# Fused cross-attention and 64-expert layer on one core: second batch's q and k products before the first scores, stand-in rounds and token products placed elsewhere

## What was changed

The start: iteration 1 is run as "front" (only what makes q and k of batch 1) and then as "back" (the rest, which is the scores of batch 0) on PE and DVE. The constants' block and its wait come after "back". In iteration 0 the x of batch 0 is copied ahead of its context, which has its own bank, and the remainder of k has its own buffer. A first activation comes ahead of ACT's wait for the biases. The end: the 16 stand-in rounds are put into iterations 5 and 30 to 34, the second-norm transposes and the gates of iteration 33 come later, the token products of the last batch are placed between the count and the gates' product, the counts of `warm` differ, the transpose of the stand-ins comes ahead of the last iteration, and `row_tiles` (44 products) is replaced by `warm(30)`.

```diff
 PE
-            DRAIN = ({}, {3: 3, 6: 6, 8: 6, 10: 6, 13: 20, 15: 6}, {10: 12, 13: 8}, {})
+            DRAIN = ({}, {3: 3, 6: 6, 8: 6, 10: 6, 13: 34, 15: 6}, {10: 28, 13: 18}, {})
...
-            def iteration(pair, odd):
+            def iteration(pair, odd, part="all"):
                 nxt = batch(pair, odd, -1)
                 b0, b1_, b2_, b3, b4, b5 = (batch(pair, odd, lag) for lag in range(6))
+                if part == "front":
+                    nxt, b1_, b2_, b3, b4, b5 = (NONE,) * 6
+                fresh = b0.valid and part != "back"
...
-                    if drain == 0:
-                        warm(2)
-                    elif isinstance(b0.n, int) and b0.n == 1:
-                        warm(2, st_ps[1])
+                    if part == "front":
+                        warm({0: 36, 4: 12, 6: 10}.get(s, 0), st_ps[1])
+                    elif part == "back":
+                        warm(3, st_ps[1])
...
+                    if s == 1 and drain == 1:
+                        gates_of(b4)
-                    if s == 0 and b0.valid:
-                        if b0.first:
-                            warm(8)
+                    if s == 0 and fresh:
                         wait(pe, xn_s, b0.n * NT + NT)
-                        wait(pe, cT_s, b0.n * 2 + 2)
+                        if not b0.first:
+                            wait(pe, cT_s, b0.n * 2 + 2)
...
-                    if s == 13 and b3.valid:
+                    if s == (15 if drain == 0 else 13) and b3.valid:
                         wait(pe, rx_s, b3.n * NT + NT)
...
-                    if s == 15 and b3.valid:
-                        wait(pe, x2T_s, b3.n + 1)
...
+                    if s == 15 and b3.valid and drain != 0:
+                        gates_of(b3)
...
             ramp_up(iteration, FIRST, 1)
+            iteration(0, 1, "front")
+            iteration(0, 1, "back")
             pe.wait_ge(const_in, N_CONST * DMA)
...
-            warm(30)
-            ramp_up(iteration, 1, 2)
+            warm(10, st_ps[1])
             pe.wait_ge(const_a, 2)
...
-            ramp_down(iteration)
-            mm(tab_all, zeros[:], zeros[:], start=False, stop=True, skip_group_check=True).then_inc(tab_p, 1)
+            ramp_down(iteration, end=LAST)
             pe.wait_ge(neg2_s, NB * 2)
             pe.wait_ge(borrowed_s, 1)
             tr(wa_ps[:, 0, 0:E], borrowed[:], ident[0:E, 0:E]).then_inc(borrowed_p, 1)
+            ramp_down(iteration, first=LAST)
+            mm(tab_all, zeros[:], zeros[:], start=False, stop=True, skip_group_check=True).then_inc(tab_p, 1)
...
-            row_tiles()
+            warm(30)
 ACT
+                        if b0.first:
+                            context(b0)
...
-                    if s == 14 and nxt.valid:
...
+                    if s == 14 and nxt.valid and not nxt.first:
+                        context(nxt)
+            act.wait_ge(pool_c, 2)
+            nc.scalar.activation(expl[:, 0, 0:1], ones[:, 0:1], ACT.Copy)
             act.wait_ge(bias_in, 4 * DMA)
             ramp_up(iteration, FIRST, 1)
-            act.wait_ge(pool_c, 2)
 DVE
-            ROUNDS = {(0, 5): (0,), (0, 7): (1,), (0, 11): (2,), (0, 12): (3,), (0, 14): (4,), (0, 15): (5,),
-                      (1, 5): (6,), (1, 6): (7,), (1, 7): (8, 9), (1, 13): (10, 11), (1, 14): (12, 13, 14), (1, 15): (15,)}
+            ROUNDS = {(5, 3): (0,), (5, 10): (1,), (30, 3): (2,), (30, 10): (3,), (31, 3): (4,), (31, 10): (5,),
+                      (32, 4): (6,), (32, 7): (7,), (32, 12): (8,), (33, 5): (9,), (33, 7): (10,), (33, 11): (11,),
+                      (33, 13): (12,), (34, 14): (13, 14, 15)}
...
-                        rest(k1_s, kb, k_parts, K_ORDER, kr_s, qp_s, b0.n * 2 + 2, k_bank(b0))
+                        rest(k1_s, kb, k_parts, K_ORDER, kr_s, qp_s, 0 if b0.first else b0.n * 2 + 2, k_bank(b0), k_left(b0))
...
             ramp_up(iteration, 0, 1)
+            iteration(0, 1, "front")
...
+            iteration(0, 1, "back")
             dve.wait_ge(const_in, N_CONST * DMA)
 POOL
+                    if s == 7 and last:
...
+                        token_ones(b4, 0, 0)
...
+                        g.tensor_tensor(count[p][:, 1, :], count[p][:, 0, :], hots[:, 0, :], ALU.add).then_inc(count_s, 1)
+                        settle(pool)
+                        token_ones(b4, 0, 1)
...
+                        token_ones(b4, 1, 0)
+                        token_ones(b4, 1, 1)
-                    if s == 7 and b4.valid:
+                    if s == 7 and b4.valid and not last:
...
             ramp_up(iteration, FIRST, 1)
+            ramp_up(iteration, 1, 3)
             pool.wait_ge(const_d, DVE_CONST + 2)
-            ramp_up(iteration, 1, 2 * LOOP_FROM)
+            ramp_up(iteration, 3, 2 * LOOP_FROM)
```

More of the change, by code:

```diff
@@ L89, in batch @@
     return Batch(pair + (odd - lag) // 2, (odd - lag) % 2)
+NONE = Batch(-5, 0)
 def wait(engine, semaphore, value):
@@ L108, in steady, with ramp_down @@
         iteration(pair, 1)
-def ramp_down(iteration):
-    for i in range(2 * LOOP_TO, LAST + 1):
+def ramp_down(iteration, first=2 * LOOP_TO, end=LAST + 1):
+    for i in range(first, end):
         iteration(i // 2, i % 2)
@@ L307, in k_bank, with k_left @@
             return wd_ps if b.first else wa_ps
+        def k_left(b):
+            return xr[1] if b.first else left
         block = stack.enter_context(nc.Block())
@@ L528, in values, with gates_of @@
                     last.then_inc(av_p, 1)
+                def gates_of(b):
+                    wait(pe, x2T_s, b.n + 1)
+                    for t in range(NT):
+                        for c in range(NK):
+                            last = mm(wd_ps[:, 0, t * E:(t + 1) * E], turned[:, t, c], gw[:, c, :],
+                                      start=(c == 0), stop=(c == NK - 1))
+                    last.then_inc(logit_p, 1)
                 def max_rows(b, hf):
@@ L577, in iteration @@
                         last.then_inc(xT_p, 1)
-                    if s == 4 and b0.valid:
+                    if s == 4 and fresh:
                         if b0.first:
@@ L593, in iteration @@
                         last.then_inc(attT_p, 1)
-                    if s == 6 and b0.valid:
+                    if s == 6 and fresh:
                         wait(pe, cT_s, b0.n * 2 + 2)
@@ L616, in iteration @@
                             for t in range(NT):
-                                last = tr(wa_ps[:, c, t * P:(t + 1) * P], cb[nxt.parity][:, t, c * P:(c + 1) * P], ident[:])
+                                last = tr(k_bank(nxt)[:, c, t * P:(t + 1) * P], cb[nxt.parity][:, t, c * P:(c + 1) * P], ident[:])
                         last.then_inc(cT_p, 1)
@@ L813, in first_part, with context @@
                                              bias=bias[:, half:half + 1]).then_inc(done, 1)
+                def context(b):
+                    wait(act, cT_p, b.n + 1)
+                    wait(act, v_p, b.n - 1)
+                    copy(c_parts[b.parity][:, 0], k_bank(b)[:], cT_s)
+                    wait(act, cp_s, b.n)
+                    copy(cT[:], k_bank(b)[:], cT_s)
                 for s in range(NH):
@@ L857, in iteration @@
                         copy(v_ones[b1_.parity][:, :, :, 0:HD], wa_ps[:].rearrange("p t (h d) -> p t h d", d=HD), v_s)
-                    if s == 13 and b3.valid:
+                    if s == (15 if b1_.ended else 13) and b3.valid:
                         wait(act, x2T_p, b3.n + 1)
@@ L902, in _, with iteration @@
             v = nc.vector
-            ROUNDS = {(0, 5): (0,), (0, 7): (1,), (0, 11): (2,), (0, 12): (3,), (0, 14): (4,), (0, 15): (5,),
-                      (1, 5): (6,), (1, 6): (7,), (1, 7): (8, 9), (1, 13): (10, 11), (1, 14): (12, 13, 14), (1, 15): (15,)}
-            def iteration(pair, odd):
+            ROUNDS = {(5, 3): (0,), (5, 10): (1,), (30, 3): (2,), (30, 10): (3,), (31, 3): (4,), (31, 10): (5,),
+                      (32, 4): (6,), (32, 7): (7,), (32, 12): (8,), (33, 5): (9,), (33, 7): (10,), (33, 11): (11,),
+                      (33, 13): (12,), (34, 14): (13, 14, 15)}
+            def iteration(pair, odd, part="all"):
                 nxt = batch(pair, odd, -1)
                 b0, b1_, b2_, b3, b4 = (batch(pair, odd, lag) for lag in range(5))
+                if part == "front":
+                    nxt, b1_, b2_, b3, b4 = (NONE,) * 5
+                fresh = b0.valid and part != "back"
                 def neg_second(b, hf):
@@ L919, in neg_second, with rest @@
                                            ALU.subtract).then_inc(neg2_s, 1)
-                def rest(first, bias, parts, order, done, before, count, bank=wa_ps):
+                def rest(first, bias, parts, order, done, before, count, bank=wa_ps, left=left):
                     wait(dve, first, b0.n * 2 + 2)
@@ L938, in iteration @@
                 for s in range(NH):
-                    if isinstance(b1_.n, int) and b1_.n >= NB:
```

(53 more changed lines are left out.)

## The program it belongs to

```python
x = x + attention(layernorm(x), ctx)        # q = xn @ q_w + q_b; k, v = ctx @ kv_w + kv_b; softmax; proj
xn = layernorm(x)
logits = xf @ gate_w + gate_b                # xf: 8192 x 256, 64 experts
top_l, top_i = top_k(logits, 3); gates = softmax(top_l)
pos = (cumsum(oh, axis=0) * oh).sum(-1) - 1  # place of a token in its expert, oh the one-hots of top_i
buf = zeros(64, 128, 256).at[fe, pos].set(xf[tok], mode='drop')
h = gelu(einsum('ecd,edh->ech', buf, w1) + b1)
y = einsum('ech,ehd->ecd', h, w2) + b2
out = x + zeros.at[tok].add(y[fe, min(pos, 127)] * fg * (pos < 128))
```

## Baseline

| | before |
|---|---|
| median of three runs | 1288.77 us (1288.77 to 1289.12) |
| the profiled execution, its own time | 1285.79 us |
| its span in the profile | 1284.1 us |
| PE busy | 1229.4 us, 96% |
| DVE busy | 767.6 us, 60% |
| DVE maxima of the scores (L946) | 512 of 682 ns |
| attention, from the start to the first expert's transposes | 0 to 802.9 us |
| experts | 802.9 us to the end |
| 200 to 700 us: PE busy, DVE busy | 492.04 us, 454.84 us |

### Its profile

How to read it: one execution, slowest core, us unless ns; L and a number is a source line. 1 busy time by engine, 2 the same in 40 slices (tenths; PEclk the granted TensorE clock), 3 DMA queues, 4 the chain that set the end, 5 groups by cost and what they waited for, 6 DMA issues and landing times. The chain is left out here.

```text
span 1284.1 us, 34810 instructions
## 1 busy us (share of the span) xinstructions
PE 1229.4 (96%) x10418; PEld 1020.6 (79%) x10418; DVE 767.6 (60%) x2413; ACT 669.9 (52%) x1572; POOL 668.3 (52%) x1041
## 2 busy tenths in 40 slices
PE   7789999999999999999999996999999999999997
PEld 5567767777777777777777765899999999999996
DVE  3578988989899898989989886112112112111111
ACT  4367667776777767677677661332322323323322
POOL 4346666676766667676666644333433433433322
PEclk8899999999999999999999998999999999999999
DMA  6456556665656666565665556999999999999992
GB/s 170 121 138 170 158 156 174 164 174 152 178 158 170 174 164 175 151 178 156 170 174 147 155 161 185 261 307 325 319 333 325 329 334 331 324 323 327 320 297 54
DMA packets 402903, 275.58 MB, mean 215 GB/s; under 512 B 25953, under 2 KB 388193, under 8 KB 402849
## 3 DMA queue, kind: packets, MB, share of 16 engines
q1 hardware_dynamic: 390560, 256.01, 70.5%
q0 software_dynamic: 12288, 18.88, 6.5%
HBM read 221.88 MB, written 52.43 MB: 214 GB/s over the span
## 5 line engine op out<-in xcount | busy, mean ns | idle before, releaser
L946 DVE TENSOR_REDUCE mx<-sm_ps 128x2 f32<-128x512 f32 x512 | 340.3, 682 | 48.4 <-PE sm_ps L502 46.5
L821 ACT ACTIVATE prob<-st_ps 128x512 f32<-128x512 f32 x512 | 296.7, 595 | 52.2 <-PE st_ps L512 44.2
L1316 POOL DMA_INDIRECT out<-prob,idx x64 | 101.9, 1591 | 252.3 <-DVE prob L1154 210.3
L502 PE MATMUL sm_ps<-k_stack,q_stack 96*128 96x256 bf16 x1024 | 199.8, 276 | 15.3 <-DMA k_stack<-k_dram 9.2
L512 PE MATMUL st_ps<-q_stack,k_stack 98*128 98x256 bf16 x1024 | 197.6, 274 | 1.5 <-DMA q_stack<-neg 1.5
L889 ACT ACTIVATE prob<-st_ps,b1c 128x128 f32<-128x128 f32 x256 | 73.0, 368 | 159.2 <-PE st_ps L737 159.2
L889 ACT ACTIVATE prob<-sm_ps,b1c 128x128 f32<-128x128 f32 x256 | 72.9, 368 | 157.6 <-PE sm_ps L737 157.6
L525 PE MATMUL av_ps<-prob,v_ones 128*32 128x256 f32 x2048 | 137.0, 385 | 0.0
L502 PEld LDWEIGHTS sm_ps<-k_stack,q_stack 96*128 96x128 bf16 x1024 | 81.6, 99 | 69.3 <-issue 30.1
L1138 DVE TENSOR_SCALAR pick<-picks 128x128 fp32r (+1 forms) x64 | 14.6, 228 | 196.3 <-PE wd_ps L751 98.7
L737 PEld LDWEIGHTS sm_ps<-prob,w1r 128*128 128x128 f32 x1024 | 119.3, 192 | 2.5 <-DVE prob L1136 0.9
(11 more groups left out here) (192 smaller groups left out, 2231.0 us busy)
## 6 DMA issues: line engine op xcount, KB each, us to landing
w1r<-in_L_ffn_w SPq DMA_DIRECT2D x64, 1024.0 KB, 7.3
w2r<-in_L_ffn_w SPq DMA_DIRECT2D x128, 512.0 KB, 5.9
q_dram<-q_parts SPq DMA_DIRECT2D x32, 384.0 KB, 2.8
k_dram<-k_parts SPq DMA_DIRECT2D x32, 384.0 KB, 3.2
q_stack<-q_dram SPq DMA_DIRECT2D x64, 192.0 KB, 3.5
k_stack<-k_dram SPq DMA_DIRECT2D x64, 192.0 KB, 3.2
rows_dram<-rows SPq DMA_DIRECT2D x32, 320.0 KB, 2.5
xb<-in_x SPq DMA_DIRECT2D x32, 256.0 KB, 3.8
```

The costliest lines, as they stand in the source:

```text
L502: last = mm(sm_ps[h % 2][:, t], q_stack[p][0:ROWS, h, t * P:(t + 1) * P], k_stack[p][0:ROWS, h, :], start=True, stop=True)
L821: nc.scalar.activation(prob[quad % 2][:, s % 4], st_ps[s % 2][:], ACT.Exp, scale=float(HD) ** -0.5).then_inc(prob_s, 1)
L946: v.tensor_reduce(mx[b1_.parity][:, :, s], sm_ps[s % 2][:], AX.X, ALU.max).then_inc(mx_s, 1)
L1316: g.indirect_dma_start(out_rows[:, :], bass.IndirectOffsetOnAxis(ap=idx[r][:], axis=0), y[r % YS], None, compute_op=ALU.add).then_inc(y_ou ...
```

## Timing with the edit

Run time stayed within half a per cent, down by 0.26%.

| | before | after |
|---|---|---|
| median | 1288.84 us, 8 runs (1285.66 to 1292.52) | 1285.11 us, 8 runs (1284.39 to 1285.92) |
| the profiled execution, its own time | 1285.79 us | 1285.92 us |
| its span | 1284.1 us | 1283.6 us |
| first expert's transposes start | 802.85 us | 802.61 us |
| length of a batch in the loop, in this trace | 22.48 us | 22.76 us |

The change takes 0.9974 of the time before, with a 95% interval of 0.9963 to 0.9985: about 3.4 us (0.26% of 1288.84). Timed again beside the kernel before, it had 0.9970 (0.9958 to 0.9982). The forecast was 7.3 us. The two profiled executions lie at opposite ends of what their kernels do (the last row says why, further on), so the traces differ by 0.5 us only.

A forecast was written before the change was run, and what follows sets the result against it. PE was taken to bound the pipeline from about 80 to 750 us and the experts, so only start and drain could give: 3 + 1.5 + 1.8 + 0.8 + 0.7 + 0.5 - 1 = 7.3 us, so 1281.5 us, range 1275 to 1287.

The forecast's parts named there:

- 4.5 from the start: Start: batch 1's scores begin near 49.5 instead of 52.5 us, 3 us, plus 1.5 us from avoiding part of the lower clock.
- 3.8 from the end: Drain: residual add 1.8 us, table's products 0.8, longer warm-ups against clock falls 0.7, row tiles replaced by warm products 0.5.
- 1 us of cost for the DVE rounds: Pipeline: nine stand-in rounds of 0.95 us move into iterations where DVE is 91% busy; 1 us is charged.
- the step that failed: Start: "front" ends at 32 us, batch 0's uninterrupted scores at 45, batch 1's scores start near 49.5 instead of 52.5: 3 us.
- the prediction's premise: Start and drain: PE bounds the stretches between, whose lengths stay, so whatever start and drain give reaches the end whole.
- The clock: Start: PE avoids part of the lower clock (0.62 granted from 50 to 60 us), shortening the second batch's latency by 1.5 us.
- The rival named in the prediction: Start and drain: warm products at twice their time delay batch 0's scores 7 us, drain's gain eaten; about 1292 us; slower 0.07.
- the residual add: Drain: it no longer waits behind two rounds of stand-ins until 780.34 us after the last projection's end at 778.54: 1.8 us.
- the table's products: Drain: token products placed earlier leave DVE's slot one-hots as the table's products' last input, 0.8 us sooner than 796.78 us.
- row tiles against warm products: Drain: row tiles took 4.05 us from 798.80; thirty warm products take 3.2 at full clock: 0.5 us, the gather ending the wait.
- the clock 0.7 and 0.7 at the gates: Drain: longer warm-ups fill the gaps in which the clock fell: 0.7 us.

## Review

### Why the prediction was right in its direction and twice too high in its size

The forecast was 1281.5 us, 7.3 us less: 4.5 from the start, 3.8 from the end, 1 us of cost for the DVE rounds moved into the full pipeline. Measured were 1285.11 us, inside the range of 1275 to 1287 us, but by the ratio 3.4 us less, under half. The direction was right, the start's term was not, and the end gave at least what was forecast for it.

**The main cause.** As timed, the whole gain is made at the end, and the start gives none. With the end's part alone the kernel took 0.9959 of the time before (0.9939 to 0.9978), 5.3 us less (2.8 to 7.8) where 3.8 less 1 was forecast. With the start's part alone it took 1.0009 (0.9994 to 1.0024), a gain of 0.8 us at most where 4.5 was forecast. What holds the start is ACT: its two writes of ones to the k stacks, 7.12 us, stand ahead of the copies of batch 1's x. With these writes moved behind the copies of batch 1's q and k, and nothing else, the complete change went from 0.9974 and 0.9970 to 0.9929 (0.9913 to 0.9945).

**The start: the step that failed.** The prediction said that "front" would end at 32 us, batch 0's scores at 45 and batch 1's scores start near 49.5. The ones were seen there, and seen to come ahead of the copies, but they were to start 5 us sooner and started 3.8 us sooner, and the chain behind them was not added up. It reads: ones until 26.3 us, two copies of x, POOL's remainder until 28.7, q products of 2.90 us where the kernel before took 1.65, k products until 35.3, then on DVE the remainder of k and two memsets of 1.02 us, which the new order puts ahead of the first maximum. That maximum started at 38.13 us, not 32. From there the lengths were well judged: 12 us of maxima (13 forecast) and 4.4 us of constants' block (4), so batch 1's scores started at 54.56 us, 2.1 later than before. Making batch 1's q and k first only pays if they cost the first scores less than they save; here the first maximum was put off by 5.0 us, for a wait of 3.08 us on a DMA. The traces are kinder to the start than the times: the k store of batch 8 comes at 204.6 to 205.8 us in three traces with the complete change and at 207.4 to 207.8 in three without (one of each three with one small DVE operation more a batch). Why 2 to 3 us there don't show in the time of the start alone is open; the prediction's premise that whatever the start gives reaches the end whole was not borne out by it.

**The clock** (1.5 us forecast). The granted clock from 50 to 60 us rose from 0.62 to 1.00, and batch 2's k store turned from 2.1 us late at the scores to 1.9 early. At batch 3's store 0.9 us were left of the lead. From 70 to 80 us the clock was 0.83, and 1.00 in that trace of the kernel before; but of three further traces of the kernel before, two of them with a memset more, two have 0.78 and 0.85 there: the fall occurs without the change too. The rival named in the prediction, stand-ins at half the clock that push batch 0's scores back by 7 us, did show, in the q products and in 10 stand-ins that took 2.36 us from 31.6 us on (1.26 at the full clock), but cost some 2 us.

**The end** (3.8 us forecast). Its four terms came about as forecast: the residual add 1.8 forecast and 1.76 measured, the table's products 0.8 and 0.8, row tiles against warm products 0.5 and 0.6, the clock 0.7 and 0.7 at the gates (granted 0.58 to 0.81 from 790 to 805 us in all five traces without the end's change, 1.00 in all six with it). Missing was 1 us on POOL: in the kernel before, DVE's slot one-hots, behind a round, ran beside the rows' normalisation, which took 2.17 us and now takes 1.18. The stretch from batch 31's k store to the first expert shrank by 4.3 us, in two further pairs of traces by 2.2 and 3.5.

**The rounds** (1 us of cost forecast). Batches 30 and 31 took 46.98 us instead of 45.84 between k stores: 1.1 us; in the second pair of traces 46.73 and 45.04, or 1.7. About right.

**What was not foreseen and seems to cancel out.** In the loop, whose instructions the change leaves as they are, a batch took 22.76 us in one trace of the changed kernel and 22.48 in another, and both lengths appear without the change. From the k store of batch 8 to that of batch 29 that is 5.2 to 5.5 us, more than the whole effect: a comparison of one trace of each kernel would have read the change as 0.5 us. The Trainium skill's page "SBUF — State Buffer", section "SBUF: two separate sides", says of the port pair that VectorE and GpSimd share: "whichever of {DVE op in a 2-port perf mode, or with two SBUF inputs (only against a GpSimd op that reads SBUF); GpSimd op} starts first gets the pair for the whole instruction". The traces agree that one of the two is held until the other ends: where POOL's 0.19 us operation is recorded at 1.02, it ends 0.05 us after DVE's one-hots, which have two inputs in SBUF. Which started first they don't resolve, as POOL's record begins 0.00 to 0.02 us ahead of DVE's where it is held and 0.01 to 0.04 us where it isn't. A small memset on DVE ahead of the one-hots, with which no trace showed the held operation, left the ratio where it was (0.9968).

**Left open.** Why the kernel before spreads over 5 to 8 us and the complete change over 1.5 in each comparison. The granted clock goes with it: of fifteen executions of the kernel before, the five shortest (1281.4 to 1282.8 us) were granted 0.987 to 0.989 over the whole, the four longest (1285.6 to 1287.7) 0.984 or 0.985, and all executions of the complete change 0.992 to 0.995; no run changed the clock alone. Open too is why the ratio gained more than the 2.8 us of the traces when the ones were moved, though the traced execution was the slowest of its six.

### What to carry to other kernels

When work is moved ahead of a wait on one engine, add up its chain on every engine that it passes through, with what stands in front of it there in program order: a long write that nobody needs yet, harmless behind the old order, becomes the first link of the new one. Price the products behind such a hold at the lower clock. And before a loop's length is put down to a change, take a second trace of both kernels: here two operations that start some 0.02 us apart on two engines go with a difference of 5 us in the span of either.

### What the runs showed of the hardware

A tile of 4 bytes a partition, allocated ahead of the experts' weights, slowed the weights' loads. The DMA issues of the complete change with a DVE memset more and its tile in the middle of the memory (KB each, median us from issue to landing):

```profile
w1r<-in_L_ffn_w SPq DMA_DIRECT2D x64, 1024.0 KB, 9.5
w2r<-in_L_ffn_w SPq DMA_DIRECT2D x128, 512.0 KB, 8.2
```

And with the same memset, its tile behind all others:

```profile
w1r<-in_L_ffn_w SPq DMA_DIRECT2D x64, 1024.0 KB, 7.3
w2r<-in_L_ffn_w SPq DMA_DIRECT2D x128, 512.0 KB, 5.7
```

From 860 to 1240 us the first moved 297 GB/s and the second 325, and the experts, with PE busy in all of the 380 us in the second and in 373.9 in the first, took 31.5 us longer (512.4 for 480.9). The Trainium skill's page "DMA: Bandwidth & Descriptors", section "How a descriptor splits into AXI transactions", says that a transaction starts at a 256 B boundary, so that a descriptor which doesn't start on one costs extra beats. No run here shows where a descriptor starts, and the page tells it of what a transaction reads, while the tiles that the small one shifts are written by these loads: it is a possible reason, not a shown one. Which tile's start matters was not tried.
